# Masked attention weights from a second exponential of masked scores instead of a product on VectorE

## The chip, the cores and the metric

The kernel runs on one core of one Trainium2 chip. The metric is the device time of one execution in microseconds. Three runs of the kernel before gave 1231.58 to 1237.74 us, median 1236.16.

## The reference

Sixteen graphs of 512 nodes with 128 features go through two encoders. The first is a multi-head attention (8 heads of 16) whose values depend on the edge type, then a feed-forward block with layer norms. The second is a two-layer graph attention with its own feed-forward block. The change touches the first attention only. What it computes, cut to the core:

```python
scores = jnp.einsum('bhid,bhjd->bhij', q, k) / np.sqrt(dh)
attn = jax.nn.softmax(scores, axis=-1)
out = jnp.zeros_like(q)
for r in range(Wv.shape[0]):                      # 4 edge types
    v_r = (src @ Wv[r] + bv[r]).reshape(Bb, Nn, h, dh).transpose(0, 2, 1, 3)
    mask = (adj_matrix == r)[:, None]
    out = out + jnp.einsum('bhij,bhjd->bhid', attn * mask, v_r)
```

The adjacency holds zeros and ones here, so two edge types occur. The kernel has a fast path for this (tag "f" in the tile names): the output is the unmasked weights times v_0, plus the weights masked by adj = 1 times (v_1 - v_0). A general path for four types follows in the code and is entered only if a flag computed on the chip says so.

## The kernel before

The attention runs through 16 batches (graphs). A batch has 8 units: two head groups of four heads (units 0 to 3 and 4 to 7), and in each group four chunks of 128 key nodes. A unit is a block of weights of 128 keys by four heads by 512 queries. Its four heads are two pairs: pair 0 is heads 0 and 1 of the group, pair 1 heads 2 and 3. Steps are written out by hand for each engine, unit by unit, with semaphores between the engines; the middle batches run in a hardware loop of two batches.

In one unit:

- TensorE forms the transposed scores in `st_ps`, four banks, one per head (`scores`, L817). The row maxima are in the stacked operands already, as extra rows, so the scores come out shifted.
- ScalarE takes the exponential of each pair into `probs` (`exp_pair`, L459; two per unit, 1024 columns each).
- VectorE multiplies pair 0 by the transposed mask `maskT` into `masked` (`mask_unit`, L599); GpSimd does pair 1 (`mask_pair`, L345) after it has waited for VectorE's mask of that unit.
- One unit later TensorE gathers: four matmuls with `probs` (`gather` with r = -1) and four with `masked` (both L835), in float32, which the trace shows as eight each. They accumulate in `out_ps` over a group.

Ahead of a group, its row maxima are needed: TensorE computes the scores in natural layout in two buffers of `nat_ps` (`natural`, L804, two matmuls at a time, two such pairs in most units), VectorE reduces each (`take_nat`, L568). At units 2 and 6 VectorE splits the maxima in three parts (`split_max`, L576 and on), at units 3 and 7 TensorE turns them (`turn_max`, L769), and ScalarE and VectorE copy half of them each into the stacked operands (`take_max`, L431 and L589). The scores of the next group and its natural scores wait for these copies.

TensorE's order within step u is: gather(u-1, unmasked), at u = 3 and 7 `turn_max`, a natural pair (not at 3 and 7), gather(u-1, masked), at 3 and 7 a natural pair, a small job (`misc_a`: projections, turnings), scores(u+1), mostly another natural pair, a second small job (`misc_b`). ScalarE's order in step u is: copies out of PSUM that belong to the unit (`take_out`, `take_back`, `take_attn`, `take_qk`, `take_mask`), exponential (u+1, pair 0), at u = 6 `take_rest`, at u = 2 and 6 `take_max`, exponential (u+1, pair 1), and then `take_x`, `take_mask`, `measure_adj` (L452, u = 1) or `make_neg` (L425, u = 5 and 7).

`make_neg` forms a negative mask `neg_out` (0 where there is an edge, -9e15 where there is none) for the second encoder, which reads it from memory; the store is on SP's queue.

In the last batch, units 3 to 7 are masked by VectorE for both pairs (`mask_both`, L610).

Of the kernel before, what the change touches and what calls it, by code (L numbers as in the profile page):

```python
# [6 lines left out]
BF16 = mybir.dt.bfloat16  # L7
I32 = mybir.dt.int32
ALU = mybir.AluOpType
ACT = mybir.ActivationFunctionType  # L10
# [43 lines left out]
def attention(nc, B, x, adj, weights, attn_dram, neg_dram, part_dram, consts, ahead, flag, general):  # L54
# [24 lines left out]
    with phase(nc) as (ctx, sems):  # L79
# [21 lines left out]
        k_stack = [sb(f"k_stack{p}", [STACK, HEADS, N], BF16) for p in range(2)]  # L101
        v_stat = [sb(f"v_stat{p}", [P, CH, T, HEADS, 32], F32) for p in range(2)]
        maskT = [sb(f"maskT{p}", [P, R, CH, N], BF16) for p in range(2)]
        neg_out = sb("neg_out", [P, CH, N], BF16)
        row_max = sb("row_max", [P, HG, HPG, CH], F32)
        max_part = sb("max_part", [P, CH, HPG, MROWS], BF16)
        max_rest = sb("max_rest", [P, CH, HPG], F32)
# [48 lines left out]
        max_turned, max_ready, max2_ready = sem("max_turned"), sem("max_ready"), sem("max2_ready")  # L156
        st_done, exp_done, mask_done, gathered = sem("st_done"), sem("exp_done"), sem("mask_done"), sem("gathered")
        pool_mask_done = sem("pool_mask_done")
        out_ready, out_turned, den_ready, norm_ready = sem("out_ready"), sem("out_turned"), sem("den_ready"), sem("norm_ready")
        norm_turned, back_ready = sem("norm_turned"), sem("back_ready")  # L160
        wo_done, attn_ready, attn_stored = sem("wo_done"), sem("attn_ready"), sem("attn_stored")
# [4 lines left out]

        nats_of = [[2, 3], [4, 5], [6, 7], [0, 1], [2, 3], [4, 5], [6, 7], [0, 1]]
        NMASK = R * 2
        CASTS = R if general else CH

        block = ctx.enter_context(nc.Block())

        def nats_in(u, b, last):

            if u < CH - 1:
                return b, 0, 1, nats_of[u]
            return b + 1, 1, (1 if u == UNITS - 1 else 0), ([] if last else nats_of[u])

        def nat_count(n, g):

# [24 lines left out]
        def _(sp):  # L205
# [37 lines left out]
                    for t in range(2):  # L243
                        load_rows(nc.sync, p, slice(0, HEADS), t, stack_loaded)

            def store_neg(n):
                after(neg_ready, 2 * (n + 1))
                sp.dma_start(neg_dram[n], neg_out[:]).then_inc(neg_stored, 16)

            def store_attn(n):  # L250
                after(attn_ready, n + 1)
# [21 lines left out]
            def step(b, p, first=False, last=False, b2=True, b3=True):  # L273
                if not first:
                    store_attn(b - 1)
                if last:
                    load_late()
                elif not b2:
                    load_ahead()
                if b3:  # L280
                    load_x(b + 3)
                if b2:
                    load_adj(b + 2)
                    load_stacks(b + 2, p)
                if not last and not general:
                    store_neg(b + 1)

            load_x(1)
            load_stacks(0, 0)
            load_adj(1)  # L290
            load_x(2)
            if not general:
                store_neg(0)
            load_stacks(1, 1)
            batches(sp, step)
            store_attn(B - 1)
# [6 lines left out]
        def _(pool):  # L303
# [34 lines left out]
            def mask_pair(b, p, u, first):  # L338

                if not (first and u < 2):  # L340
                    pool.wait_ge(gathered, b * UNITS + u - 1)
                pool.wait_ge(exp_done, (b * UNITS + u + 1) * 2)
                pool.wait_ge(mask_done, b * UNITS + u + 1)
                pool.wait_ge(mask_ready, (b + 1) * NMASK)
                nc.gpsimd.tensor_tensor(  # L345
                    masked[:, u % 2, 2:4, :], probs[:, u % 2, 2:4, :],
                    maskT[p][:, 0, u % CH, :].rearrange("p (a n) -> p a n", a=1).broadcast_to([P, 2, N]),
                    ALU.mult).then_inc(pool_mask_done, 1)
# [29 lines left out]
            nc.gpsimd.tensor_tensor(ahead["beta1_b2"][:], ahead["cols"][:, 1:2], ahead["cols"][:, 4:5], ALU.add).then_inc(bias_ready, 1)  # L378
            pool.wait_ge(half_ready, 1)
            if not general:  # L380
                pool.wait_ge(mask_done, B * UNITS)
            pool.wait_ge(late_in, 16 * 4)
            pool.wait_ge(res_ready, 1)
            nc.gpsimd.tensor_tensor(late[:, 2], late[:, 2], ahead["bo_rows"][:].rearrange("p (a d) -> p a d", a=1).broadcast_to([P, CH, D]),
# [7 lines left out]
        def _(act):  # L392
# [28 lines left out]
            def make_neg(n, p, c):  # L421

                act.wait_ge(mask_ready, NMASK * n + c + 1)
                act.wait_ge(neg_stored, (n + 1) * 16)
                nc.scalar.activation(neg_out[:, 2 * c:2 * c + 2, :], maskT[p][:, 0, 2 * c:2 * c + 2, :], ACT.Copy,  # L425
                                     scale=-NEG, bias=NEG).then_inc(neg_ready, 1)

            def take_max(n, p, g):
# [26 lines left out]
            def exp_pair(b, u, pair, first=False):  # L455
                act.wait_ge(st_done, (b * UNITS + u) * 2 + pair + 1)
                if pair == 0 and not (first and u < 2):
                    act.wait_ge(gathered, (b * UNITS + u - 1) * R)
                nc.scalar.activation(probs[:, u % 2, 2 * pair:2 * pair + 2, :], st_ps[:, 2 * pair:2 * pair + 2, :],  # L459
                                     ACT.Exp, scale=SCALE).then_inc(exp_done, 1)  # L460

            take_x(0)
            take_qk(0, 0, misc[:])
            take_qk(0, 1, st_ps[:, 0, :])
# [23 lines left out]
            def step(b, p, first=False, last=False, b2=True, b3=True):  # L488
                for u in range(UNITS):
                    def exp_next(pair):  # L490
                        if u + 1 < UNITS:
                            exp_pair(b, u + 1, pair, first)
                        elif not last:
                            exp_pair(b + 1, 0, pair)

                    if u == 0 and not first:
                        take_out(b - 1, 1)
                    if u == 4:
# [43 lines left out]
        def _(dve):  # L542
# [125 lines left out]
            def step(b, p, first=False, last=False, b2=True, b3=True):  # L668
# [11 lines left out]

                for u in range(UNITS):
                    n, _, g, nats = nats_in(u, b, last)
                    early = nats and u % CH < CH - 1
                    half_of_maxima(u)
                    if general:
                        for k in nats:
                            take_nat(n, g, k)
                        maxima(u)
                        read_a(b, p, u, first, last)
                        read_b(b, p, u, first, last)  # L690
                        for r in range(R):
                            for pair in range(2):
                                mask_unit(b, p, u, pair, r, first)
                    else:
                        if early:
                            take_nat(n, g, nats[0])
                        if u > 0:
                            read_b(b, p, u - 1, first, last)
                        if last and u >= CH - 1:
                            mask_both(b, p, u)  # L700
                        else:
                            mask_unit(b, p, u, 0, 0, first)
                        if early:
                            take_nat(n, g, nats[1])
                        maxima(u)
                        if not early:
                            for k in nats:
                                take_nat(n, g, k)
                        read_a(b, p, u, first, last)
                    if u == 3 and not general and not last:  # L710
                        note_adj(b + 1)
# [28 lines left out]
        def _(pe):  # L740
# [63 lines left out]
                    nc.tensor.matmul(nat_ps[:, j, :], q_stack[p][0:KROWS, h, c * P:(c + 1) * P],  # L804
                                            k_stack[p][0:KROWS, h, :], start=True, stop=True).then_inc(nat_done, 1)

            def scores(b, p, u, first=False):

                g, jc = u // CH, u % CH
                for pair in range(2):  # L810
                    if jc == 0:
                        pe.wait_ge((max_ready, max2_ready)[pair], b * HG + g + 1)
                    if not (first and u == 0):
                        pe.wait_ge(exp_done, (b * UNITS + u - 1) * 2 + pair + 1)
                    for i in range(2):
                        h = g * HPG + 2 * pair + i
                        last = nc.tensor.matmul(st_ps[:, 2 * pair + i, :], k_stack[p][0:STACK, h, jc * P:(jc + 1) * P],  # L817
                                                q_stack[p][0:STACK, h, :], start=True, stop=True)
                    last.then_inc(st_done, 1)

            def gather(b, p, u, r, last=False):
# [6 lines left out]
                elif general:  # L828
                    pe.wait_ge(mask_done, ((b * UNITS + u) * R + r + 1) * 2)
                else:  # L830
                    pe.wait_ge(mask_done, b * UNITS + u + 1)
                    if not (last and u >= CH - 1):
                        pe.wait_ge(pool_mask_done, b * UNITS + u + 1)
                for i in range(HPG):
# [48 lines left out]
            def step(b, p, first=False, last=False, b2=True, b3=True):  # L883
                q = 1 - p
                for u in range(UNITS):
# [7 lines left out]
                    if have:  # L893
                        if pu % CH == 0:
                            pe.wait_ge(out_ready, pb * HG + pu // CH)
                        gather(pb, pp, pu, -1)
                    if u == 3:
                        turn_max(b, 1)
                    if u == 7 and not last:
# [11 lines left out]
                    if nats and not general and u % CH == 0:  # L911
                        natural(n, np_, g, nats[1])
                    if u + 1 < UNITS:
                        scores(b, p, u + 1)
                    elif not last:
                        scores(b + 1, q, 0)
                    if general:
# [1051 lines left out]
```

## Time and profile before

| | |
|---|---|
| runs, median (range) | 1236.16 us (1231.58 to 1237.74) |
| profiled execution, its own time | 1237.07 us |
| its span, first to last instruction | 1235.3 us |
| mean granted TensorE clock | 0.968 |
| busy: TensorE, VectorE, ScalarE, GpSimd | 89%, 79%, 61%, 51% of the span |

The span is that of one execution, and the busy shares are averages over it. The attention fills it up to about 750 us; the encoders' remaining parts, which the change does not touch, fill the rest. Times inside the span are counted from its start.

### The profile page before, as it was taken

To read this page: it belongs to the slowest core of one execution; us is meant where nothing else is said; L and a number is where in the kernel's file an instruction comes from. 1 tells how busy PE (TensorE), PEld (TensorE's weight loads), DVE (VectorE), ACT (ScalarE), POOL (GpSimd) and SP (SyncE) were. 2 spreads that over 40 slices of the span, in tenths; PEclk is the share of its full clock that TensorE was granted. 3 is DMA by queue.
4 is the path that set the end of the run, shared out by engine and by line. 5 is a ranking of instruction groups with operands and counts; after the bars stand their busy time and mean duration, and the time that the engine had idled before them with its cause. 6 is when DMAs were issued, how large, how long until landed. Compare 5 with 4: busy or idle time off the path is not lost. (4 is left out here: it accounts for less than half of the span.)

```text
span 1235.3 us, 23225 instructions
## 1 busy us (share of the span) xinstructions
PE 1104.0 (89%) x7114; PEld 587.2 (48%) x7114; DVE 973.3 (79%) x2179; ACT 750.6 (61%) x1114; POOL 631.8 (51%) x458
## 2 busy tenths in 40 slices
PE   3889999899899899999999996999967999999985
PEld 1223233323323323323323322777756888888864
DVE  3888888888888888888888885555568899999952
ACT  3565676666666667667567563655646666666641
POOL 4466656655656666656565632556412444444442
PEclk7899999999999999999999997999988999999998
DMA  6635425534544552652652512223413233333220
GB/s 136 132 81 120 94 89 108 93 101 94 93 104 91 110 101 78 143 86 75 128 94 77 88 49 63 75 84 100 137 53 111 95 112 92 104 110 92 77 61 18
DMA packets 88377, 115.81 MB, mean 94 GB/s; under 512 B 9856, under 2 KB 61440, under 8 KB 88320
## 3 DMA queue, kind: packets, MB, share of 16 engines
q1 hardware_dynamic: 87280, 114.40, 38.0%
q10 hardware_dynamic: 1040, 0.72, 0.3%
q8 instruction: 27, 0.44, 0.2%
q14 instruction: 30, 0.25, 0.1%
HBM read 81.54 MB, written 33.55 MB: 93 GB/s over the span
## 5 line engine op out<-in xcount | busy, mean ns | idle before, releaser
L568 DVE TENSOR_REDUCE row_max_f<-nat_ps_f 128x1 f32<-128x512 f32 x512 | 326.9, 683 | 79.2 <-PE nat_ps_f L804 77.4
L345 POOL TENSOR_TENSOR masked_f<-probs_f,maskT_f 128x1024 f32<-128x1024 f32 x123 | 262.1, 2131 | 241.6 <-DVE masked_f L599 108.6
L459 ACT ACTIVATE probs_f<-st_ps_f 128x1024 f32<-128x1024 f32 x256 | 251.3, 1023 | 82.5 <-PE st_ps_f L817 81.4
L804 PE MATMUL nat_ps_f<-k_stack_f,q_stack_f 96*128 96x512 bf16 x512 | 168.3, 394 | 45.6 <-DVE row_max_f L568 24.3
L599 DVE TENSOR_TENSOR masked_f<-probs_f,maskT_f 128x1024 f32<-128x1024 f32 x123 | 170.6, 1387 | 0.5
L835 PE MATMUL out_ps_f<-masked_f,v_stat_f 128*32 128x512 f32 x1024 | 143.3, 610 | 0.5 <-DVE masked_f L610 0.5
L804 PEld LDWEIGHTS nat_ps_f<-k_stack_f,q_stack_f 96*128 96x128 bf16 x512 | 40.3, 98 | 217.6 <-DVE row_max_f L568 146.7
L835 PE MATMUL out_ps_f<-probs_f,v_stat_f 128*32 128x512 f32 x1024 | 138.6, 614 | 0.6 <-issue 0.2
L817 PE MATMUL st_ps_f<-q_stack_f,k_stack_f 108*128 108x512 bf16 x512 | 134.2, 381 | 0.3
L1594 ACT ACTIVATE g_E<-g_tm,g_neg_top 128x512 f32<-128x512 f32 x128 | 90.5, 710 | 17.3 <-DVE g_neg_top L1815 17.3
L326 POOL TENSOR_SCALAR adj_is_f<-adj_in_f 128x512 bf16<-128x512 int32 x64 | 95.3, 1490 | 3.3 <-DMA adj_in_f<-in_adj 3.3
L1810 DVE CUSTOM_DVE_ANT_0 g_tm<-g_tm,g_neg 128x512 f32<-128x512 f32 x128 | 95.7, 793 | 0.0
L1800 DVE SCALAR_TENSOR_TENSOR g_tm<-t_ff_ps,g_uv,g_a 128x512 f32<-128x512 f32 x128 | 87.0, 741 | 10.0 <-ACT g_a L1586 10.0
L817 PEld LDWEIGHTS st_ps_f<-q_stack_f,k_stack_f 108*128 108x128 bf16 x512 | 47.6, 98 | 61.0 <-issue 13.6
L1521 POOL TENSOR_TENSOR g_whs<-g_wh,g_inv_sums 128x520 f32<-128x520 f32 (+1 forms) x32 | 37.8, 1181 | 74.0 <-DVE g_inv_sums L1821 57.1
L1699 PE MATMUL t_ff_ps<-g_whs,g_E 128*128 128x130 f32 x512 | 65.0, 288 | 7.4 <-POOL g_whs L1521 7.4
L1285 PE MATMUL t_ff_ps<-t_yT,t_w 128*128 128x512 f32 x128 | 60.0, 613 | 10.4 <-SPq L1161 9.4
L1699 PEld LDWEIGHTS t_ff_ps<-g_whs,g_E 128*128 128x128 f32 x512 | 63.5, 204 | 7.8 <-POOL g_whs L1521 6.5
L1756 PE MATMUL t_y_ps<-g_w_ff,g_rT 128*128 128x128 f32 x512 | 65.7, 275 | 0.0
L1275 PE MATMUL t_y_ps<-t_w,t_gT 128*128 128x128 f32 x512 | 65.1, 275 | 0.0
L1714 PE MATMUL t_z_ps<-g_whs,g_E 128*128 128x128 f32 x512 | 65.0, 275 | 0.0
L1714 PEld LDWEIGHTS t_z_ps<-g_whs,g_E 128*128 128x128 f32 x512 | 62.3, 192 | 4.3 <-issue 4.3
(168 smaller groups left out, 1827.9 us busy)
## 6 DMA issues: line engine op xcount, KB each, us to landing
adj_in_f<-in_adj SPq DMA_DIRECT2D x16, 1024.0 KB, 5.2
g_neg<-neg SPq DMA_DIRECT2D x32, 512.0 KB, 3.4
part<-qk_part_f SPq DMA_DIRECT2D x16, 768.0 KB, 3.3
q_stack_f<-part SPq DMA_DIRECT2D x90, 128.0 KB, 4.3
k_stack_f<-part SPq DMA_DIRECT2D x90, 128.0 KB, 7.5
neg<-neg_out_f SPq DMA_DIRECT2D x16, 512.0 KB, 8.8
x_in_f<-in_x SPq DMA_DIRECT2D x16, 256.0 KB, 2.8
attn<-attn_sb_f SPq DMA_DIRECT2D x16, 256.0 KB, 2.0
```

The lines of the kernel that those rows point to most:

```text
L326: nc.gpsimd.tensor_scalar(adj_is[:, rows], adj_in[:, rows], value, None, op).then_inc(adj_cast, 1)
L345: nc.gpsimd.tensor_tensor(masked[:, u % 2, 2:4, :], probs[:, u % 2, 2:4, :], maskT[p][:, 0, u % CH, :].rearrange("p (a n) -> p a n", a=1). ...
L459: nc.scalar.activation(probs[:, u % 2, 2 * pair:2 * pair + 2, :], st_ps[:, 2 * pair:2 * pair + 2, :], ACT.Exp, scale=SCALE).then_inc(exp_d ...
L568: nc.vector.tensor_reduce(row_max[:, g, k // 2, c:c + 1], nat_ps[:, j, :], AX_X, ALU.max).then_inc(nat_used, 1)
L599: nc.vector.tensor_tensor(masked[:, slot, 2 * pair:2 * pair + 2, :], probs[:, u % 2, 2 * pair:2 * pair + 2, :], maskT[p][:, r, u % CH, :]. ...
L804: nc.tensor.matmul(nat_ps[:, j, :], q_stack[p][0:KROWS, h, c * P:(c + 1) * P], k_stack[p][0:KROWS, h, :], start=True, stop=True).then_inc( ...
L817: last = nc.tensor.matmul(st_ps[:, 2 * pair + i, :], k_stack[p][0:STACK, h, jc * P:(jc + 1) * P], q_stack[p][0:STACK, h, :], start=True, s ...
L835: done = nc.tensor.matmul(out_ps[32 * i:32 * i + 32, :], v_stat[p][:, jc, t, g * HPG + i, :], src[:, i, :], start=(jc == 0 and t == 0), st ...
L1594: nc.scalar.activation(E[l][:, c, :], tm[l][:, p, c, :], ACT.Exp, bias=neg_top[l][:, p, c:c + 1], accum_out=sums[l][:, c:c + 1]).then_inc( ...
L1699: last = nc.tensor.matmul(w_parts[:, i // 2, i % 2, 0:D + 2], E[0][:, c, i * P:(i + 1) * P], whs[0][:, c, :], start=(c == 0), stop=(c == C ...
L1714: last = nc.tensor.matmul(o_ps[:, i, :], E[1][:, c, i * P:(i + 1) * P], whs[1][:, c, :], start=False, stop=(c == CH - 1))
L1810: nc.vector.tensor_tensor_reduce(out=tm[l][:, p, c, :], in0=tm[l][:, p, c, :], in1=neg[l][:, c, :], scale=1.0, scalar=LOWEST, op0=ALU.add, ...
```

## The change

In the fast path pair 0 is no longer masked on VectorE. In the 123 units that `mask_unit` served (all but the last five of the last batch):

- `neg_out` gets a second buffer, one for each parity of the batch, since TensorE now reads it during the batch.
- TensorE adds the negative mask to the scores of pair 0 with two identity matmuls per unit (`mask_scores`, after the unmasked gather of the unit before). It waits until ScalarE has taken the unmasked exponential of pair 0.
- ScalarE takes a second exponential of the two banks into `masked` (`exp_masked`), ahead of everything else in step u.
- The scores of pair 0 of the next unit wait for that second exponential as well, since it reads the banks that they overwrite.
- GpSimd's mask no longer waits for VectorE's; the masked gather waits for `act_mask_done` in place of `mask_done`.

```diff
-        neg_out = sb("neg_out", [P, CH, N], BF16)
+        neg_out = [sb(f"neg_out{p}", [P, CH, N], BF16) for p in range(2)]
+        TWICE = () if general else tuple(range(UNITS))
...
-                pool.wait_ge(mask_done, b * UNITS + u + 1)
+                if u not in TWICE:
+                    pool.wait_ge(mask_done, by_dve(b, u, False))
...
+            def exp_masked(b, u):
+
+                act.wait_ge(score_masked, by_act(b, u))
+                nc.scalar.activation(masked[:, u % 2, 0:2, :], st_ps[:, 0:2, :], ACT.Exp, scale=SCALE).then_inc(act_mask_done, 1)
...
+                    if u in TWICE and not (last and u >= CH - 1):
+                        exp_masked(b, u)
                     if u == 0 and not first:
                         take_out(b - 1, 1)
...
-                        else:
+                        elif u not in TWICE:
                             mask_unit(b, p, u, 0, 0, first)
...
+            def mask_scores(b, p, u):
+
+                pe.wait_ge(exp_done, (b * UNITS + u) * 2 + 1)
+                pe.wait_ge(neg_ready, 2 * b + 1 + (u % CH) // 2)
+                for i in range(2):
+                    last = nc.tensor.matmul(st_ps[:, i, :], ident_b[:], neg_out[p][:, u % CH, :], start=False, stop=True,
+                                            skip_group_check=True)
+                last.then_inc(score_masked, 1)
...
+                    if pair == 0 and before_in(b, u, last):
+                        pe.wait_ge(act_mask_done, by_act(*before_in(b, u, last)))
...
-                    pe.wait_ge(mask_done, b * UNITS + u + 1)
+                    if u in TWICE and not (last and u >= CH - 1):
+                        pe.wait_ge(act_mask_done, by_act(b, u))
+                    else:
+                        pe.wait_ge(mask_done, by_dve(b, u, last))
...
                         gather(pb, pp, pu, -1)
+                    if u in TWICE and not (last and u >= CH - 1):
+                        mask_scores(b, p, u)
                     if u == 3:
                         turn_max(b, 1)
```

## Rows read from the trace of the kernel before

**Rows 1.** The page, part 1: busy time, share, instructions of each engine.

```profile
PE 1104.0 (89%) x7114; PEld 587.2 (48%) x7114; DVE 973.3 (79%) x2179; ACT 750.6 (61%) x1114; POOL 631.8 (51%) x458
```

**Rows 2.** Stretch 100 to 600 us: busy time by engine, granted clock, DMA.

```profile
100.00:600.00 500.00, 463.09 (x2887) 158.93 (x2890) 424.34 (x656) 325.11 (x377) 301.53 (x156) 0.99 0.47 99
```

**Rows 3.** Groups by line, 100 to 600 us: busy us, mean ns, idle before.

```profile
L568 DVE TENSOR_REDUCE row_max_f<-nat_ps_f 128x1 f32<-128x512 f32 x355 | 227.1, 683 | 53.9 <-PE nat_ps_f L804 52.6
L345 POOL TENSOR_TENSOR masked_f<-probs_f,maskT_f 128x1024 f32<-128x1024 f32 x89 | 189.6, 2130 | 171.8 <-DVE masked_f L599 69.7 <-issue 54.1 <-ACT probs_f L459 29.8
L459 ACT ACTIVATE probs_f<-st_ps_f 128x1024 f32<-128x1024 f32 x178 | 174.7, 1023 | 56.3 <-PE st_ps_f L817 55.7
L599 DVE TENSOR_TENSOR masked_f<-probs_f,maskT_f 128x1024 f32<-128x1024 f32 x89 | 124.9, 1404 | 0.3
L804 PE MATMUL nat_ps_f<-k_stack_f,q_stack_f 96*128 96x512 bf16 x356 | 114.8, 389 | 25.1 <-DVE row_max_f L568 15.8 <-ACT q_stack_f L431 8.1
...
L817 PE MATMUL st_ps_f<-q_stack_f,k_stack_f 108*128 108x512 bf16 x356 | 92.6, 379 | 0.0
...
L576 DVE TENSOR_SCALAR max_part_f<-row_max_f 128x16 bf16<-128x16 f32 x22 | 23.0, 1046 | 1.4
```

**Rows 4.** TensorE in order of time, one batch: start, duration, idle before.

```profile
359.71 1.13 PE L817 MATMUL st_ps_f<-q_stack_f,k_stack_f 108*128 108x512 bf16 x4
361.93 0.39 PE L804 MATMUL nat_ps_f<-k_stack_f,q_stack_f 96*128 96x512 bf16 x1 [1.09 <-DVE row_max_f L568]
...
366.52 1.03 PE L817 MATMUL st_ps_f<-q_stack_f,k_stack_f 108*128 108x512 bf16 x4
...
372.14 1.03 PE L817 MATMUL st_ps_f<-q_stack_f,k_stack_f 108*128 108x512 bf16 x4
373.01 0.60 PE L804 MATMUL nat_ps_f<-k_stack_f,q_stack_f 96*128 96x512 bf16 x2
...
373.97 1.07 PE L835 MATMUL out_ps_f<-probs_f,v_stat_f 128*32 128x512 f32 x8
374.97 0.60 PE L804 MATMUL nat_ps_f<-k_stack_f,q_stack_f 96*128 96x512 bf16 x2
375.51 1.06 PE L835 MATMUL out_ps_f<-masked_f,v_stat_f 128*32 128x512 f32 x8
...
377.00 1.03 PE L817 MATMUL st_ps_f<-q_stack_f,k_stack_f 108*128 108x512 bf16 x4
...
383.04 1.03 PE L817 MATMUL st_ps_f<-q_stack_f,k_stack_f 108*128 108x512 bf16 x4
...
399.48 1.03 PE L817 MATMUL st_ps_f<-q_stack_f,k_stack_f 108*128 108x512 bf16 x4
...
402.15 0.44 PE L769 MATMUL nat_ps_f<-ident_b,max_part_f 128*12 128x128 bf16 x5 [0.65 <-DVE max_part_f L583]
...
403.96 0.60 PE L804 MATMUL nat_ps_f<-k_stack_f,q_stack_f 96*128 96x512 bf16 x2 [0.33 <-ACT q_stack_f L431]
404.40 1.13 PE L817 MATMUL st_ps_f<-q_stack_f,k_stack_f 108*128 108x512 bf16 x4
```

**Rows 5.** ScalarE in order of time, in the same batch.

```profile
376.40 0.20 ACT L452 ACTIVATION_READ_ACCUMULATOR adj_dist_f<-adj_in_f 128x1 f32 x1
...
400.60 1.02 ACT L459 ACTIVATE probs_f<-st_ps_f 128x1024 f32<-128x1024 f32 x1
...
402.80 1.02 ACT L431 ACTIVATE q_stack_f<-nat_ps_f 12x1024 bf16<-12x1024 bf16 x1 [0.24 <-PE nat_ps_f L769]
403.84 1.02 ACT L459 ACTIVATE probs_f<-st_ps_f 128x1024 f32<-128x1024 f32 x1
405.11 1.94 ACT L459 ACTIVATE probs_f<-st_ps_f 128x1024 f32<-128x1024 f32 x2 [0.24 <-PE st_ps_f L817]
```

**Rows 6.** VectorE in order of time, at the end of that batch.

```profile
403.53 2.32 DVE L599 TENSOR_TENSOR masked_f<-probs_f,maskT_f 128x1024 f32<-128x1024 f32 x1
```

**Rows 7.** Stretch 315 to 320 us: busy time by engine, granted clock.

```profile
315.00:320.00 5.00, 3.70 (x13) 0.53 (x12) 3.15 (x6) 2.47 (x3) 2.12 (x1) 0.66 0.56 202
```

More of the change, by code:

```diff
@@ L158, in attention @@
         pool_mask_done = sem("pool_mask_done")
+        score_masked, act_mask_done = sem("score_masked"), sem("act_mask_done")
         out_ready, out_turned, den_ready, norm_ready = sem("out_ready"), sem("out_turned"), sem("den_ready"), sem("norm_ready")
@@ L177, in nats_in, with by_dve, by_act @@
             return b + 1, 1, (1 if u == UNITS - 1 else 0), ([] if last else nats_of[u])
+        def by_dve(b, u, last):
+            if general:
+                return b * UNITS + u + 1
+            whole = UNITS - len(TWICE)
+            return b * whole + sum(1 for w in range(u + 1) if w not in TWICE or (last and w >= CH - 1))
+        def by_act(b, u):
+            return b * len(TWICE) + sum(1 for w in range(u + 1) if w in TWICE)
         def nat_count(n, g):
@@ L244, in load_stacks, with store_neg @@
                         load_rows(nc.sync, p, slice(0, HEADS), t, stack_loaded)
-            def store_neg(n):
+            def store_neg(n, p):
                 after(neg_ready, 2 * (n + 1))
-                sp.dma_start(neg_dram[n], neg_out[:]).then_inc(neg_stored, 16)
+                sp.dma_start(neg_dram[n], neg_out[p][:]).then_inc(neg_stored, 16)
             def store_attn(n):
@@ L285, in step @@
                 if not last and not general:
-                    store_neg(b + 1)
+                    store_neg(b + 1, 1 - p)
             load_x(1)
@@ L292, in _ @@
             if not general:
-                store_neg(0)
+                store_neg(0, 0)
             load_stacks(1, 1)
@@ L380, in _ @@
             if not general:
-                pool.wait_ge(mask_done, B * UNITS)
+                pool.wait_ge(mask_done, by_dve(B - 1, UNITS - 1, True))
             pool.wait_ge(late_in, 16 * 4)
@@ L424, in make_neg @@
                 act.wait_ge(neg_stored, (n + 1) * 16)
[L425 removed]
+                nc.scalar.activation(neg_out[p][:, 2 * c:2 * c + 2, :], maskT[p][:, 0, 2 * c:2 * c + 2, :], ACT.Copy,
                                      scale=-NEG, bias=NEG).then_inc(neg_ready, 1)
@@ L805, in natural, with before_in, scores @@
                                             k_stack[p][0:KROWS, h, :], start=True, stop=True).then_inc(nat_done, 1)
-            def scores(b, p, u, first=False):
+            def before_in(b, u, last):
+                n, w = (b, u - 1) if u else (b - 1, UNITS - 1)
+                return (n, w) if w in TWICE and not (last and u and w >= CH - 1) and not (isinstance(n, int) and n < 0) else None
+            def mask_scores(b, p, u):
[5 more added lines that the diff above has]
+                last.then_inc(score_masked, 1)
+            def scores(b, p, u, first=False, last=False):
                 g, jc = u // CH, u % CH
@@ L913, in step @@
                     if u + 1 < UNITS:
-                        scores(b, p, u + 1)
+                        scores(b, p, u + 1, last=last)
                     elif not last:
```

## The prediction

> **What bounds the kernel now.** I read the profile from the whole to one batch. The page puts TensorE first, busy 89% of the span [rows 1]. The stretch from 100 to 600 us, about eleven steady batches of the attention, has TensorE busy 463 of 500 us, VectorE 424, ScalarE 325 and GpSimd 302, at a granted clock of 0.99 of full speed [rows 2]. So TensorE leads, and VectorE is close behind; the reader should ask whether TensorE's missing 37 us are VectorE's doing.
>
> The groups by line answer in part [rows 3]. VectorE's two large items are the row maxima (355 of 683 ns) and the masks (89 of 1404 ns, the work that the change takes away). TensorE's idle time ahead of the natural scores is 25.1 us, 15.8 of it for the row maxima and 8.1 for ScalarE. That is some 2.3 us in each of the eleven batches: TensorE does wait for VectorE, but little.
>
> The order in time of one batch shows where [rows 4]. The four score matmuls of a unit start at 359.71 (unit 0), 366.52 (1), 372.14 (2), 377.00 (3), 383.04 (4), 399.48 (7), and 404.40 begins the next batch: 44.69 us. Inside unit 2 nothing is idle: scores 0.87 us to the natural pair, 0.96 for that pair and a small transposition, 1.00 for the unmasked gather, 0.54 for a natural pair, 1.49 for the masked gather and the next small job. The waits stand at the ends of the two head groups: 1.09 us idle before 361.93 for a row maximum, 0.65 before 402.15 for the split maximum, 0.33 before 403.96 for ScalarE. The first of these is the mask's work: VectorE's mask at 403.53 took 2.32 us where its mean is 1.40 [rows 3, 6], and the maxima stand behind it.
>
> **What the change removes.** 123 masks of VectorE, 8 in a full batch: 8 x 1.40 = 11 us of VectorE per batch. On the path that sets the end only TensorE's waits for VectorE are worth anything. They are at most all idle time, 37 x 44.69 / 500 = 3.3 us per batch. GpSimd's wait for VectorE's mask goes too; it is worth nothing by itself, since its 2.1 us mask [rows 3] is needed only by the masked gather one unit later.
>
> **What it adds on TensorE.** Two matmuls per unit, identity by negative mask, 512 columns in bf16. No such operation is in the trace. The nearest are the score matmuls: their records last 379 ns [rows 3], but four of them take 0.87 us up to the next start [rows 4], so one occupies the engine for 0.215 us. The two bounds are 0.215 and 0.379; I take the first, as matmuls in a row are pipelined. That is 0.43 us a unit, 8 x 0.43 = 3.44 us a batch (6.1 at the upper bound). The weight load lies under the matmul before.
>
> The Trainium skill, page "TensorE: Matmul & The Clock Gate", section "Back-to-back issue gap", gives 131 ns per matmul of 512 columns in a sustained stream with weight loads. By that figure the 16 matmuls would be 2.1 us a batch and the result 20 us lower, near 1264; the rows here show 0.215.
>
> **What it adds on ScalarE.** One exponential of 1024 columns per unit, 1.02 us by its record [rows 3], 0.92 when it follows another (two take 1.94) [rows 5]. ScalarE goes from 325/500, 29.1 us a batch, to some 37 of 48: not the bound by sum. But it stands at the head of ScalarE's queue, and pair 0 of the next scores waits for it. So I go unit by unit: the masked exponential of unit u starts at the later of (a) the mask matmuls' start + 0.7 us (scores at 404.40, their exponential at 405.11) and (b) ScalarE free; TensorE goes on 0.14 us after its end (403.82 to 403.96) [rows 4, 5].
>
> - *Ordinary units (1, 4, 5, 6).* Between mask matmuls and the next scores TensorE has 0.43 + 0.54 + 1.49 = 2.46 us of work. The chain needs 0.7 + 1.02 + 0.14 = 1.86. It is hidden, with 0.6 us to spare; without that cover a late ScalarE would cost its lateness. Price 0.43 each, 1.72 together. The jobs queued behind it on ScalarE (take_out, take_qk, take_mask) wait for TensorE's small job of the same unit anyway.
> - *Unit 2.* ScalarE's distance measure ends 4.46 us after the scores (376.60 against 372.14), the masked exponential then ends at 5.48, and TensorE goes on at 5.62 instead of 4.86: +0.76, of which 0.33 is a new wait.
> - *Unit 7.* ScalarE does exponential 0, one part of q and k, the copy of the maxima, exponential 1, then the masked one. Exponential 0 ends 2.14 after the scores (401.62 against 399.48); the mask matmuls go at 2.28, the turning of the maxima at 2.71. Then, by the rows, +0.65 the copy, +1.04 exponential 1, +0.92 the masked one, +1.02 its end, +0.14: 6.48 instead of 4.92. That is +1.56: the scores of the next group now wait for three ScalarE operations in a row, not for the copy alone.
> - *Unit 3.* The same chain of 3.77 us, from a turning at 0.87 scores + about 0.6 projection + 1.00 gather + 0.43 masks = 2.9: 6.67 instead of 6.04, +0.63.
> - *Unit 0.* Here the time comes back. With VectorE free, the natural pair follows the scores at once: 0.87 scores + 0.44 natural + 1.00 gather + 0.43 mask + 0.54 natural + 0.99 gather + 0.53 projection (taken as the small transposition, 0.96 - 0.44) + 0.44 natural = 5.24 against 6.81: -1.57.
>
> Sum: 1.72 + 0.76 + 1.56 + 0.63 - 1.57 = +3.1 us a batch; 15 full batches +46.5, and the three units of the last batch about +0.5. The profiled execution took 1237.07 us (span 1235.3), 0.9 above the median of the runs: 1237 + 47 = **1284 us**.
>
> **Costed at nothing.** The second buffer of the negative mask only adds memory; its matmuls wait for mask chunks written a unit or more ahead. The store and every other DMA stay where they are. The split of the maxima stays on VectorE and comes earlier by the mask, about 1.2 us; its first operation takes 1.05 us [rows 3].
>
> **Rivals.**
> *TensorE's idle time pays for it (not slower).* Every wait vanishes, VectorE's and ScalarE's, and the new ones don't arise. The rows leave 3.3 us of idle time a batch, against 3.44 us of matmuls: about +0.1 a batch, 1239; counting the small gaps that pipelined records hide (some 0.9 us more) and the clock dips, 1225. It speaks for it that VectorE is 85% busy and is named at most of the waits; against it, that ScalarE's chain stands exactly where VectorE's wait was. It decides if the masked exponential of units 3 and 7 ends before TensorE's 2.4 us of other work does. Chance 0.11 (half a gain over 0.5%, half no change).
>
> *The ScalarE chain is longer.* If the exponential comes 0.5 us later everywhere (slower hand-over, an exponential of freshly added scores), the spare 0.6 us hides it in the ordinary units, but units 2, 3 and 7 pay: 1.5 x 15 = 22 us, 1306. The same price holds if GpSimd, whose masks now start earlier, holds up VectorE's split of the maxima beyond its cover. Chance 0.12.
>
> *The clock.* One 5 us window at a group's end shows a granted clock of 0.66 [rows 7]: (1 - 0.66) x 5 = 1.7 us lost, after TensorE had idled between matmuls. The whole stretch has 0.99, some 5 us lost, so about one batch in three or four pays it. If each batch did, 25 us would replace some 7: +18, 1302. If none did: 1277. The new wait of about 1.3 us in unit 7 stands where the old one of 1.09 stood, so I expect about as many. Chance 0.10. The Trainium skill's same page, section "HAM oscillation — how this bites in real kernels", tells of a loop that falls to the lower clock in each iteration because of a wait in each; here the wait was in every batch, and the fall in few.
>
> *The mask matmuls run at the gather's pace.* Its eight passes of 512 columns take 1.00 us, 0.125 each [rows 4], the shortest spacing in the rows. Then the change adds 16 x 0.125 = 2.0 us a batch, 1.4 less than in the sum: 1262. But the gather's passes stand in separate column strips (128*32), and the mask matmul fills all columns as the scores do. Chance 0.03.
>
> **How the numbers follow.** The forecast has 0.64. Its own range is 1262 to 1306: the new waits can be half as long (-10), VectorE's mask may hold back more than the one wait (up to 0.3 us a batch, -5), the clock can go either way (-7, +18). The range for 8 in 10 is 1255 to 1308; it leaves out the not-slower rival, a part of the longer chains, and the upper bound of the matmul (6.1 a batch, 1324). Less than 0.5%, 6 us, can't be told from no change here: faster 0.06, same 0.05, slower 0.89.
>
> **What would show it.** In the profile after: two identity matmuls a unit at 0.22 us spacing; VectorE's busy time down by 165 to 175 us and no wait for a row maximum after the last scores of a group; unit 0 near 5.2 us, unit 7 near 6.5, unit 3 near 6.7, unit 2 near 5.6; scores waiting for the new exponential in units 2, 3 and 7 alone; a batch of 47 to 48 us. The prediction is wrong if scores wait in ordinary units too, or nowhere, or if the batch stays under 46.

## The result and the profile after

| | before | after |
|---|---|---|
| four runs each, median (range) | 1236.57 us (1231.58 to 1237.74) | 1281.32 us (1279.45 to 1282.13) |
| ratio of the runs | | 1.037, 95% interval 1.035 to 1.039 |
| profiled execution, span | 1235.3 us | 1278.8 us |
| mean granted clock | 0.968 | 0.965 |

The change makes the kernel 44.8 us, 3.7%, slower. The page's first part, and the same stretch as in [rows 2], of the kernel after (busy time by engine in the order TensorE, its weight loads, VectorE, ScalarE, GpSimd; then granted clock and DMA):

```profile
PE 1160.1 (91%) x7360; PEld 611.5 (48%) x7360; DVE 802.0 (63%) x2056; ACT 869.3 (68%) x1237; POOL 628.6 (49%) x458
```

```profile
100.00:600.00 500.00, 471.97 (x2900) 165.52 (x2900) 284.04 (x539) 386.81 (x439) 285.40 (x149) 0.99 0.45 95
```

VectorE falls from 973 to 802 us over the span, by 171, as foreseen (165 to 175), and from 424 to 284 in the stretch. TensorE rises from 463 to 472 of the 500. The engine that led before leads still more, and the one that was relieved was not the one to relieve.

The groups by line, over the same stretch:

```profile
L589 DVE TENSOR_REDUCE row_max_f<-nat_ps_f 128x1 f32<-128x512 f32 x337 | 216.9, 685 | 152.4 <-PE nat_ps_f L825 152.2
...
L825 PE MATMUL nat_ps_f<-k_stack_f,q_stack_f 96*128 96x512 bf16 x336 | 105.0, 383 | 9.4 <-ACT q_stack_f L445 7.7
...
L854 PE MATMUL st_ps_f<-q_stack_f,k_stack_f 108*128 108x512 bf16 x336 | 87.1, 381 | 16.3 <-ACT masked_f L479 16.3
L479 ACT ACTIVATE masked_f<-st_ps_f 128x1024 f32<-128x1024 f32 x84 | 86.1, 1025 | 21.5 <-PE st_ps_f L838 21.5
...
L838 PE MATMUL st_ps_f<-neg_out_f,ident_b 128*128 128x512 bf16 x168 | 51.0, 385 | 1.7 <-ACT probs_f L473 1.7
...
L597 DVE TENSOR_SCALAR max_part_f<-row_max_f 128x16 bf16<-128x16 f32 x21 | 8.0, 383 | 2.3
```

Against [rows 3] the reader is to see three things. The natural scores (L825, L804 before) no longer wait for a row maximum: 9.4 us idle ahead of them instead of 25.1, 7.7 of it now for ScalarE. The scores (L854), which had no idle time before, have 16.3 us, all of it behind the new exponential L479. And the mask matmuls (L838) have records of 385 ns, like the scores.

TensorE in order of time, from unit 7 of one batch through the next; the scores of units 7, 0, 1, 2, 3, 4 start at 374.70, 381.11, 386.45, 392.23, 397.67, 404.28, the next ones at 410.48, 416.50 and 422.03:

```profile
374.70 1.03 PE L854 MATMUL st_ps_f<-q_stack_f,k_stack_f 108*128 108x512 bf16 x4
...
376.89 0.60 PE L838 MATMUL st_ps_f<-neg_out_f,ident_b 128*128 128x512 bf16 x2 [0.17 <-ACT probs_f L473]
377.43 0.45 PE L790 MATMUL nat_ps_f<-ident_b,max_part_f 128*12 128x128 bf16 x5
...
381.11 1.04 PE L854 MATMUL st_ps_f<-q_stack_f,k_stack_f 108*128 108x512 bf16 x4 [1.28 <-ACT masked_f L479]
381.99 0.60 PE L825 MATMUL nat_ps_f<-k_stack_f,q_stack_f 96*128 96x512 bf16 x2
...
383.51 0.60 PE L838 MATMUL st_ps_f<-neg_out_f,ident_b 128*128 128x512 bf16 x2
383.96 0.60 PE L825 MATMUL nat_ps_f<-k_stack_f,q_stack_f 96*128 96x512 bf16 x2
...
386.45 1.03 PE L854 MATMUL st_ps_f<-q_stack_f,k_stack_f 108*128 108x512 bf16 x4
...
392.23 1.03 PE L854 MATMUL st_ps_f<-q_stack_f,k_stack_f 108*128 108x512 bf16 x4
...
397.67 1.04 PE L854 MATMUL st_ps_f<-q_stack_f,k_stack_f 108*128 108x512 bf16 x4
...
404.28 1.04 PE L854 MATMUL st_ps_f<-q_stack_f,k_stack_f 108*128 108x512 bf16 x4 [0.32 <-ACT masked_f L479]
...
422.03 1.03 PE L854 MATMUL st_ps_f<-q_stack_f,k_stack_f 108*128 108x512 bf16 x4
```

ScalarE in the same stretch (copy of the maxima, exponential 1, masked exponential of unit 7; the end of the distance measure and the masked exponential of unit 2):

```profile
378.08 1.02 ACT L445 ACTIVATE q_stack_f<-nat_ps_f 12x1024 bf16<-12x1024 bf16 x1 [0.29 <-PE nat_ps_f L790]
379.12 1.02 ACT L473 ACTIVATE probs_f<-st_ps_f 128x1024 f32<-128x1024 f32 x1
380.04 1.02 ACT L479 ACTIVATE masked_f<-st_ps_f 128x1024 f32<-128x1024 f32 x1
...
396.49 0.20 ACT L466 ACTIVATION_READ_ACCUMULATOR adj_dist_f<-adj_in_f 128x1 f32 x1
396.58 1.02 ACT L479 ACTIVATE masked_f<-st_ps_f 128x1024 f32<-128x1024 f32 x1
```

The unit lengths, read from the starts of the scores here and in [rows 4]:

| unit | 0 | 1 | 2 | 3 | 4 to 6 | 7 | batch |
|---|---|---|---|---|---|---|---|
| before | 6.81 | 5.62 | 4.86 | 6.04 | 16.44 | 4.92 | 44.69 |
| predicted | 5.24 | 6.05 | 5.62 | 6.67 | 17.73 | 6.48 | 47.8 |
| after | 5.34 | 5.78 | 5.44 | 6.61 | 17.75 | 6.41 | 47.33 |

The batch of [rows 4] is one of the longer ones: before, unit 0 takes 6.64 and 6.81 us, mostly in turn, and a batch 44.53 and 44.69, mean 44.61. After, the steady batches are 47.32 to 47.41. Left out on both sides are those in which the granted clock fell: four before, 1.2 to 1.5 us longer, and three after, 1.6 us longer (unit 0 there takes 6.91 to 6.96 us instead of 5.34). So the change costs 2.72 us a steady batch in the mean.

### The profile page after: what moved, and what is told of

Its sections match the earlier page's. It is cut to its first block and busy times, and to the rows that moved or that the text cites. A ratio compares the mean times of both kernels' runs of the same rounds, so it can differ in the third digit from the quotient of the medians.

```text
span 1278.8 us, 23778 instructions
## 1 busy us (share of the span) xinstructions
PE 1160.1 (91%) x7360; PEld 611.5 (48%) x7360; DVE 802.0 (63%) x2056; ACT 869.3 (68%) x1237; POOL 628.6 (49%) x458
## 5 line engine op out<-in xcount | busy, mean ns | idle before, releaser
L825 PE MATMUL nat_ps_f<-k_stack_f,q_stack_f 96*128 96x512 bf16 x512 | 165.0, 393 | 22.2 <-ACT q_stack_f L445 11.6
L854 PE MATMUL st_ps_f<-q_stack_f,k_stack_f 108*128 108x512 bf16 x512 | 134.2, 384 | 27.2 <-ACT masked_f L479 27.1
L479 ACT ACTIVATE masked_f<-st_ps_f 128x1024 f32<-128x1024 f32 x123 | 126.1, 1025 | 32.6 <-PE st_ps_f L838 32.6
L825 PEld LDWEIGHTS nat_ps_f<-k_stack_f,q_stack_f 96*128 96x128 bf16 x512 | 48.5, 100 | 125.9 <-issue 44.9
L854 PEld LDWEIGHTS st_ps_f<-q_stack_f,k_stack_f 108*128 108x128 bf16 x512 | 45.3, 97 | 94.1 <-ACT masked_f L479 29.9
L838 PE MATMUL st_ps_f<-neg_out_f,ident_b 128*128 128x512 bf16 x246 | 75.2, 387 | 3.1 <-ACT probs_f L473 2.5
L610 DVE COPY q_stack_f<-nat_ps_f 12x1024 bf16<-12x1024 bf16 x32 | 22.3, 697 | 78.0 <-PE nat_ps_f L790 78.0
L838 PEld LDWEIGHTS st_ps_f<-neg_out_f,ident_b 128*128 128x128 bf16 x246 | 14.0, 97 | 110.1 <-ACT probs_f L473 88.2
```

Of the source, the lines that this page charges most:

```text
L479: nc.scalar.activation(masked[:, u % 2, 0:2, :], st_ps[:, 0:2, :], ACT.Exp, scale=SCALE).then_inc(act_mask_done, 1)
L838: last = nc.tensor.matmul(st_ps[:, i, :], ident_b[:], neg_out[p][:, u % CH, :], start=False, stop=True, skip_group_check=True)
```

## The experiments

All six start from the changed kernel. "Before" in each ratio is the kernel before, timed beside the experiment on the same chip (medians 1234.45 for the first four and 1235.39 for the last two).

| run | median us | ratio to before (95%) |
|---|---|---|
| matmuls_alone | 1280.20 | 1.037 (1.035 to 1.040) |
| no_second_exp | 1248.50 | 1.011 (1.009 to 1.013) |
| no_mask_work | 1198.21 | 0.970 (0.968 to 0.972) |
| early_masked_exp | 1264.85 | 1.024 (1.021 to 1.026) |
| last_unit | 1231.51 | 0.997 (0.996 to 0.998) |
| last_unit_early | 1223.29 | 0.990 (0.989 to 0.992) |

**matmuls_alone.** The mask matmuls by themselves; VectorE masks as before.

```diff
-        TWICE = () if general else tuple(range(UNITS))
+        TWICE = ()
...
-                    if u in TWICE and not (last and u >= CH - 1):
+                    if not general and not (last and u >= CH - 1):
                         mask_scores(b, p, u)
```

> The kernel before, VectorE's masks kept, with the two identity matmuls of each unit added and nothing else: no second exponential, no wait for one. Theory (a matmul occupies TensorE for 0.215 us; it is hidden only where TensorE waited for VectorE's split maximum anyway, in units 7 and 3): 6 x 0.43 + 0.14 = 2.7 us a batch, 41 us, about 1278 us. Rival (TensorE's idle time pays for the matmuls): within 15 us of the kernel before, under 1252. Rival (a matmul occupies it for the 0.38 us of its record): 70 us more, about 1306.

It took 1280.2 us, 45.8 more than before (expected 41). A batch grew by 2.77 us, which is 41.6 in fifteen; some 2 us more lie in the start, ahead of the steady batches. The matmul occupies TensorE for its spacing of 0.22 us and not for its record of 0.38, and TensorE's idle time does not pay for it. TensorE in order of time, unit 7 to unit 1 of one batch of this run:

```profile
378.48 1.13 PE L854 MATMUL st_ps_f<-q_stack_f,k_stack_f 108*128 108x512 bf16 x4
380.66 0.39 PE L825 MATMUL nat_ps_f<-k_stack_f,q_stack_f 96*128 96x512 bf16 x1 [1.05 <-DVE row_max_f L589]
...
382.73 0.60 PE L838 MATMUL st_ps_f<-neg_out_f,ident_b 128*128 128x512 bf16 x2
383.17 0.60 PE L825 MATMUL nat_ps_f<-k_stack_f,q_stack_f 96*128 96x512 bf16 x2
...
385.66 1.03 PE L854 MATMUL st_ps_f<-q_stack_f,k_stack_f 108*128 108x512 bf16 x4
```

The two mask matmuls at 382.73 give way to the natural pair at 383.17, 0.44 us later. The wait for the row maximum ahead of 380.66 is still there (1.05 us). Over a batch the units of this run grew by 0.37, 0.44, 0.43, 0.17, 0.45, 0.43, 0.43 and 0.05 us: the full price where TensorE was busy, little in units 3 and 7, where it had waited for the split maximum anyway.

**no_second_exp.** The matmuls stay; the second exponential and the waits for it go. The masked weights of pair 0 are a constant 0.5 in this run and the next, so both leave half of the masked attention out.

```diff
-                    if u in TWICE and not (last and u >= CH - 1):
-                        exp_masked(b, u)
...
-                    if pair == 0 and before_in(b, u, last):
-                        pe.wait_ge(act_mask_done, by_act(*before_in(b, u, last)))
...
+                nc.vector.memset(masked[:, :, 0:2, :], 0.5).then_inc(masked_set, 1)
```

> The changed kernel without the second exponential and the waits for it; pair 0 of the masked weights stays at a constant, so the masked half of the attention is left out for it. Theory (the second exponential costs only the waits of the scores in units 2, 3 and 7, read from the trace after as 0.15, 0.48 and 1.43 us): 2.06 us a batch less, 31 us less than the changed kernel, about 1250 us. Rival (the cost is TensorE's matmuls alone and the exponential is hidden): no different from the changed kernel, 1281.

It took 1248.5 us, 32.8 below the changed kernel (expected 31). So the exponential, which ScalarE has the time for, costs time by where it stands. Unit 7 of this run shows how (scores, turning of the maxima, next scores):

```profile
408.35 1.03 PE L851 MATMUL st_ps_f<-q_stack_f,k_stack_f 108*128 108x512 bf16 x4
...
411.08 0.44 PE L789 MATMUL nat_ps_f<-ident_b,max_part_f 128*12 128x128 bf16 x5
...
413.32 1.13 PE L851 MATMUL st_ps_f<-q_stack_f,k_stack_f 108*128 108x512 bf16 x4
```

From the turning of the maxima to the next scores it is 2.24 us here (411.08 to 413.32), and 3.68 in the kernel after (377.43 to 381.11): 1.44 us for unit 7, expected 1.43. A batch is 45.75 us (367.57 to 413.32), 1.58 below the kernel after, 24 us in fifteen batches; expected were 2.06 us and 31. Units 2, 3 and 7 give 0.15, 0.40 and 1.44 us, about as expected, but unit 0 takes 5.58 and 5.74 us in turn instead of 5.34 and gives a part back. What makes the total right all the same is the clock. What a window of 5 us loses is (1 - granted clock) x 5; summed between 60 and 745 us that is 6.8 us in the kernel after and 0 in this run, and in time the three batches with a fall are each 1.6 us longer than the others. So the total agrees better than its parts do.

**no_mask_work.** Without the matmuls too: VectorE's mask is taken away and nothing put in its place.

```diff
-                    if u in TWICE and not (last and u >= CH - 1):
-                        mask_scores(b, p, u)
```

> As the run without the second exponential, and without the identity matmuls too: what is left is only the removal of VectorE's mask of pair 0 (that half of the masked attention is left out). Theory (matmuls cost 0.43 us a unit and 0.77 in unit 7, where they also wait for the first exponential): 3.8 us a batch less than the run without the second exponential, about 1192 us, 44 us below the kernel before; that is all that freeing VectorE can give. Rival (VectorE's mask was never on the path): 1236. Rival (VectorE bounds the kernel): more than 100 us below the kernel before.

It took 1198.2 us, 36.2 below the kernel before (expected 44). That is the ceiling of what freeing VectorE gives in this order of work. Unit 7 of one batch (scores, turning, natural pair, next scores):

```profile
382.77 1.03 PE L851 MATMUL st_ps_f<-q_stack_f,k_stack_f 108*128 108x512 bf16 x4
...
384.63 0.44 PE L789 MATMUL nat_ps_f<-ident_b,max_part_f 128*12 128x128 bf16 x5
...
387.03 0.60 PE L824 MATMUL nat_ps_f<-k_stack_f,q_stack_f 96*128 96x512 bf16 x2 [0.94 <-ACT q_stack_f L445]
387.47 1.13 PE L851 MATMUL st_ps_f<-q_stack_f,k_stack_f 108*128 108x512 bf16 x4
```

The turning comes 1.86 us after the scores instead of 2.67 in the kernel before, but the wait for ScalarE's copy behind it has grown from 0.33 to 0.94 us, so unit 7 is 4.70 us, 0.27 below the run without the second exponential, where 0.77 was expected. A batch is 42.08 and 42.25 us in turn, 45.59 and 45.75 in that run, so it is 3.50 below (expected 3.8); that is 4.5 us of the miss in fifteen batches. The clock is no part of it: between 60 us and the end of the attention at 711 us one window is below full speed (1.7 us lost, in the first batch). The lower clock from 715 to 735 us (0.57) lies behind the attention, as that from 765 to 785 us (0.66) does in no_second_exp, and from the last copy of the attention's output to the last instruction the two runs take 485.9 and 485.4 us.

In steady batches, by the mean of two in turn, the three steps are: VectorE freed -2.44 us (44.61 to 42.17), matmuls +3.50 (to 45.67), second exponential +1.66 (to 47.33). In totals, which carry the clock and the start too, they are -36, +50 and +33.

**early_masked_exp.** ScalarE's order in units 3 and 7 turned round: the masked exponential before the copy of the maxima. ScalarE's part of the split of q and k (`take_rest`) and GpSimd's last step of it (`split_rest`) move back too.

```diff
-                    if u == 6 and b2:
+                    if u == 7 and b2:
                         split_rest(b + 2)
...
-                    if u in TWICE and not (last and u >= CH - 1):
+                    if u in TWICE and u not in (3, 7) and not (last and u >= CH - 1):
                         exp_masked(b, u)
...
                     exp_next(0)
-                    if u == 6 and b2:
+                    if general and u == 6 and b2:
                         take_rest(b + 2)
-                    if u == 2:
+                    if (general or u not in (2, 6)) and u == 2:
                         take_max(b, p, 1)
-                    if u == 6 and not last:
+                    if general and u == 6 and not last:
                         take_max(b + 1, 1 - p, 0)
                     exp_next(1)
+                    if not general and u in (2, 6) and u + 1 in TWICE and not (last and u + 1 >= CH - 1):
+                        exp_masked(b, u + 1)
+                    if not general and u in (2, 6):
+                        if u == 2:
+                            take_max(b, p, 1)
+                        if u == 6 and not last:
+                            take_max(b + 1, 1 - p, 0)
+                    if not general and u == 6 and b2:
+                        take_rest(b + 2)
```

> The changed kernel with ScalarE's order changed in units 3 and 7 only: exponential 0, exponential 1, the masked exponential, and then the copy of the maxima (GpSimd's last split of q and k goes behind its mask of unit 7, since ScalarE's part of it now comes later). Theory (the scores of the next group wait for three ScalarE operations behind the copy): unit 7 from 6.41 to 5.5 us, unit 3 from 6.61 to 6.45, 1.06 us a batch, 16 us less, about 1265. Rival (the wait is for something else, such as the mask matmuls' own start): unchanged, 1281.

It took 1264.85 us, 16.5 below the changed kernel, as expected in sum. TensorE from unit 7 to unit 0 and on:

```profile
415.70 1.03 PE L863 MATMUL st_ps_f<-q_stack_f,k_stack_f 108*128 108x512 bf16 x4
...
420.85 0.60 PE L834 MATMUL nat_ps_f<-k_stack_f,q_stack_f 96*128 96x512 bf16 x2 [0.95 <-ACT q_stack_f L445]
421.29 1.03 PE L863 MATMUL st_ps_f<-q_stack_f,k_stack_f 108*128 108x512 bf16 x4
422.16 0.86 PE L834 MATMUL nat_ps_f<-k_stack_f,q_stack_f 96*128 96x512 bf16 x2
422.94 1.06 PE L884 MATMUL out_ps_f<-probs_f,v_stat_f 128*32 128x512 f32 x8
```

Unit 7 is 5.59 us (415.70 to 421.29) in place of 6.41, so the wait was for that exponential, and the rival falls. But unit 3 did not gain (6.64): the natural pair ahead of the next scores now waits 0.91 us for the copy, with 0.40 in the kernel after. And unit 0 grew from 5.34 to between 5.59 and 5.75: with unit 7 shorter, the natural pairs follow each other so closely that VectorE's row maxima are late again (the pair at 422.16 takes 0.78 us to the gather; in the kernel after it is 0.53). A batch is 46.78 to 46.95 us, some 0.5 below the kernel after, 7 us in all. Three batches of the kernel after are 1.6 us longer by the clock and none is here, which gives 4.8 more. The two profiled executions differ by 14.3 us, 12.3 in the fourteen steady batches and 2.0 ahead of them; the medians differ by 2.2 more, which no trace divides. The mechanism is shown in unit 7, and half of the size came from elsewhere: that the sum agrees with the expected 16 us is luck in part.

**last_unit.** The change in unit 7 of each batch alone.

```diff
-        TWICE = () if general else tuple(range(UNITS))
+        TWICE = () if general else (7,)
```

> The change in unit 7 of each batch alone; VectorE masks pair 0 of the other seven units as before. Theory (the matmuls hide in TensorE's wait for the split maximum; unit 7 rises from 4.92 to 6.4 us by the wait for the masked exponential, unit 0 falls from 6.81 to 4.90 since no row maximum is late): 0.4 us a batch less than the kernel before, 6 us, about 1230. Rival (each changed unit costs its 0.43 us and its wait, and the gain needs all VectorE masks gone): above the kernel before, 1243 or more.

It took 1231.51 us, ratio 0.997 (0.996 to 0.998): 3.9 us below the kernel before, where 6 were expected, and on the side of the theory.

```profile
394.68 1.03 PE L854 MATMUL st_ps_f<-q_stack_f,k_stack_f 108*128 108x512 bf16 x4
...
401.18 1.02 PE L854 MATMUL st_ps_f<-q_stack_f,k_stack_f 108*128 108x512 bf16 x4 [1.37 <-ACT masked_f L479]
...
406.09 1.03 PE L854 MATMUL st_ps_f<-q_stack_f,k_stack_f 108*128 108x512 bf16 x4
```

Unit 7 is 6.50 us and unit 0 4.91; together 11.41 against 11.73 before (11.57 in every other batch). A whole batch without a fall of the clock is 44.29 us against 44.53 and 44.69 in turn, so the gain, some 5 us in fifteen batches, is not the clock's. In the unit whose mask held TensorE up most, the exchange pays for itself and a little more.

**last_unit_early.** Both of these: unit 7 alone, with the masked exponential ahead of the copy there, and `take_rest` and `split_rest` moved back as in early_masked_exp.

```diff
-        TWICE = () if general else tuple(range(UNITS))
+        TWICE = () if general else (7,)
...
-                    if u == 6 and b2:
+                    if u == 7 and b2:
                         split_rest(b + 2)
...
+                    if not general and u in (6,) and u + 1 in TWICE and not (last and u + 1 >= CH - 1):
+                        exp_masked(b, u + 1)
+                    if not general and u in (6,):
+                        if u == 2:
+                            take_max(b, p, 1)
+                        if u == 6 and not last:
+                            take_max(b + 1, 1 - p, 0)
+                    if not general and u == 6 and b2:
+                        take_rest(b + 2)
```

> The change in unit 7 of each batch alone, with ScalarE's masked exponential ahead of the copy of the maxima there (and GpSimd's last split behind its mask of unit 7). Theory: unit 7 at 5.5 us, unit 0 at 4.9, against 4.92 and 6.81 before: 1.3 us a batch less, 20 us, about 1216. Rival (the copy of the maxima, now later, makes the natural scores late and gives it all back): about 1236.

It took 1223.29 us, ratio 0.990 (0.989 to 0.992): 12.1 us below the kernel before, where 20 were expected. It is faster than both kernels.

```profile
355.34 1.03 PE L863 MATMUL st_ps_f<-q_stack_f,k_stack_f 108*128 108x512 bf16 x4
356.20 0.86 PE L834 MATMUL nat_ps_f<-k_stack_f,q_stack_f 96*128 96x512 bf16 x2
357.15 1.06 PE L884 MATMUL out_ps_f<-probs_f,v_stat_f 128*32 128x512 f32 x8
...
360.66 1.03 PE L863 MATMUL st_ps_f<-q_stack_f,k_stack_f 108*128 108x512 bf16 x4
```

Unit 0 is 5.32 us (355.34 to 360.66; 5.16 in the next batch), unit 7 5.59 (393.56 to 399.15). The expected 4.9 for unit 0 left out that the second natural pair, now close behind the first, waits for the first pair's maxima: 0.95 us from 356.20 to the gather, with 0.53 where nothing waits. It is the same give-back as in early_masked_exp, some 5 us in fifteen batches.

The rest of what is missing is in unit 3. It takes 5.98 us in most batches, but 6.17 to 6.97 in six of the fourteen, 3.8 us in all, and there TensorE waits for a transfer into the stacked operands, as in this batch (unit 3 from 414.78 to 421.45):

```profile
420.12 0.60 PE L834 MATMUL nat_ps_f<-k_stack_f,q_stack_f 96*128 96x512 bf16 x2 [1.08 <-DMA k_stack_f<-part]
```

The transfers come behind GpSimd's last split, which this order moves back: in one batch they are issued 9.1 us ahead of unit 3 (229.55 against 238.69), in last_unit 14.4 us (224.95 against 239.39), where unit 3 is 5.97 to 6.03 us in all these batches. So the later split has a price of its own. The batches without that wait, 43.64 and 43.81 us, are 0.9 us shorter than before; fifteen of them would be 13 us, less the 3.8. That no batch of this run has a fall of the clock, and four of the kernel before have one, is a part of the measured difference too.

## Why the prediction was right, and where it was off

Forecast 1284, measured 1281.3, own range 1262 to 1306.

- *The bound.* TensorE leads, and the matmuls are the larger part: matmuls_alone, with VectorE as loaded as before, takes as long (1280.2) as the whole change. Put the other way, with the matmuls there, exchanging VectorE's mask for the second exponential is even: what VectorE's absence gives, ScalarE's chain takes (a batch is 47.31 and 47.46 us in turn there, 47.33 in the kernel after).
- *The matmul's price.* 0.44 us a unit in the trace (units 4 to 6 grew together from 16.44 to 17.75; 0.45 from 383.51 to 383.96), 0.43 in the forecast. The 0.131 us of the Trainium skill ("TensorE: Matmul & The Clock Gate", "Back-to-back issue gap") is shown by no run here: both in the scores and in the mask matmuls the spacing stays at 0.215 to 0.22 us, and the measurement decides.
- *The chain in unit 7.* Turning at 2.73 us (2.71 foreseen), scores at 6.41 (6.48); the steps +0.65, +1.04, +0.92 stand in the ScalarE rows as they were forecast; only TensorE's start after the end came sooner, 0.05 us for 0.14. no_second_exp and early_masked_exp both show that the wait is for this exponential.
- *Unit 3.* 6.61 against the 6.67 foreseen. The wait named for the exponential there is 0.32 us; the rest is the matmuls and the copy.
- *Unit 0.* 5.34 against 5.24: the natural pair goes 0.88 us after the scores, no row maximum is late. The 0.10 is the first natural pair, taken at 0.44 us; the gather starts 0.53 after it (381.99 to 382.52).
- *Unit 2, mis-sized.* +0.76 was forecast, +0.58 measured. The masked exponential began 4.35 us after the scores, not 4.46 (it overlaps the accumulator read by 0.11), and TensorE went on 0.07 us after its end instead of 0.14.
- *Unit 1, mis-sized.* +0.43 was forecast, +0.16 measured. I had priced only the matmuls there; VectorE's mask of unit 0 had also held the maxima of unit 1 back, and that came back too.
- *The sum.* +2.64 us in the batches of the table and +2.72 in the mean, against +3.1. Fifteen of them are 41 us against 46.5. The copies of a group's output (take_out) that stand at 94.01 and 720.61 us before, fourteen batches apart, stand at 100.04 and 765.31 after: 38.7 us more for the fourteen, and 6.0 in the start up to the first, where the forecast reckons with one batch's 3. There the granted clock was lower: the windows from 45 to 75 us lose 5.1 us after (0.63, 0.69, 0.66) and 2.7 before. So the closeness of the total, 2.7 us, comes from small errors of opposite sign, and is luck in part: the chain, the matmuls and the return in unit 0 are as forecast, but unit 1 had a return that the forecast put at nothing, unit 2 was over-sized and the start under-sized.

- *The rivals.* TensorE's idle time paying for the matmuls is ruled out by matmuls_alone, and so is the gather's pace of 0.125 us for them, by their 0.22. The longer ScalarE chain did not come: the scores wait in units 2, 3 and 7 only. The cover of the others was needed: `make_neg` puts the exponential of units 0 and 6 at 1.10 and 1.01 us after the mask matmuls instead of 0.7 (384.61 against 383.51, 420.62 against 419.61), and the scores still come 0.8 and 0.4 us after its end. The clock did not turn worse: the windows below full speed lose 6.8 us in the stretch from 60 to 745 us in both kernels. One such window of the kernel after:

```profile
475.00:480.00 5.00, 4.22 (x15) 0.93 (x16) 1.90 (x4) 3.61 (x4) 3.41 (x2) 0.66 0.48 184
```

TensorE had idled 1.28 us ahead of 475.78, and the gather at 477.93 takes 1.93 us instead of 1.06, as at half speed: the lower of the clock's two levels, 1.2 GHz.

The Trainium skill's "HAM oscillation — how this bites in real kernels" (same page) tells of a fall in each iteration of a loop; here every batch has its wait and four of sixteen have the fall, before and after. In no_second_exp, no_mask_work and early_masked_exp, whose waits at the group's end are at most 0.4, 0.94 and 0.95 us, there was none in the steady batches of the profiled execution. That is one execution each, and that the shorter wait is the cause is not shown: in last_unit_early TensorE waits 1.38 us for a transfer ahead of 244.32, and the granted clock is 1.00 from 235 to 250 us.

## What to carry to other kernels

When work is moved off an engine, price first what it adds on the engine that leads: here 16 short matmuls a batch cost 3.5 us, and taking eleven microseconds of VectorE's masks away gave back 2.4. An engine with time to spare can still set the pace by where the new instruction stands in its queue: the second exponential cost 1.7 us a batch, and turning it round with one copy took over a quarter of that away. That turn moved a transfer back as well, and when the batches got shorter TensorE came to wait for it. Make such a change in the one unit where a wait is, before making it in all: unit 7 alone, in the better order, is 1% faster than the kernel before.

## What the runs showed of the hardware that was not expected

The first operation of VectorE's split of the maxima, on 16 columns, fell from a mean of 1046 ns [rows 3] to 383 ns (L597 above), with the same shape. GpSimd's masks now start when ScalarE is done, earlier against that operation. In unit 7 of the batches shown it ends 0.04 to 0.05 us after GpSimd's mask in either kernel. Before (VectorE, GpSimd; ends 401.45 and 401.41):

```profile
400.38 1.07 DVE L576 TENSOR_SCALAR max_part_f<-row_max_f 128x16 bf16<-128x16 f32 x1
399.28 2.13 POOL L345 TENSOR_TENSOR masked_f<-probs_f,maskT_f 128x1024 f32<-128x1024 f32 x1 [1.21 <-DVE masked_f L599]
```

After (ends 374.99 and 374.94):

```profile
374.56 0.43 DVE L597 TENSOR_SCALAR max_part_f<-row_max_f 128x16 bf16<-128x16 f32 x1
372.82 2.12 POOL L359 TENSOR_TENSOR masked_f<-probs_f,maskT_f 128x1024 f32<-128x1024 f32 x1
```

The Trainium skill ("SBUF — State Buffer", "Who interferes with whom") says that a VectorE operation in a 2-port mode and a GpSimd operation shut each other out for a whole instruction; these rows agree with it, though no run tests that operation without GpSimd beside it. (The third operation rose to a mean of 417 ns, from 182; where it took 0.63 us, it ended at 398.52, and an operation of GpSimd at 398.48.) It moved no time here, since the turning now waits for TensorE's own queue.

The granted clock differed between kernels without a plan: 6.8 us lost between 60 and 745 us in the kernels before and after and in matmuls_alone, none in no_second_exp and early_masked_exp. On differences of a few microseconds this weighs as much as the instruction that is studied.
